# Banded attention: scores and maxima one tile ahead, exponentials before the copies of older tiles

## The diff under test

On TensorE, scores(0) come before the loop and iteration t does scores(t+1), transposes(t-1), values(t), mix(t-1). On VectorE maxima(0) come before the loop and iteration t finds maxima(t+1) after scaling t-1. On ScalarE iteration t makes exponentials(t), then copies the result of t-2 out, then copies probabilities(t-1). The instructions, their shapes and the buffers are the same. The helpers score, turn and mix hold the bodies that stood in TensorE's loop.

```diff
@@ TensorE
+                score(0)
                 for t in range(NT + 1):
-                    if t < NT:
-                        if t >= 2:
-                            pe.wait_ge(exp_done, t - 1)
...
+                    if t + 1 < NT:
+                        score(t + 1)
                     if t >= 1:
-                        u = t - 1
...
+                        turn(t - 1)
                     if t < NT:
                         values(t)
                     if t >= 1:
...
+                        mix(t - 1)
@@ VectorE
+                def found(t):
+
+                    dve.wait_ge(scored, 16 * (t + 1))
+                    dve.tensor_reduce(neg_max[:, t % 2, :], scores(t), AX.X, ALU.max, negate=True).then_inc(max_done, 1)
+
+                found(0)
                 for t in range(NT + 1):
...
                         dve.tensor_tensor(s[:, u % 2, :, :], s[:, u % 2, :, :], share, ALU.mult).then_inc(scaled, 1)
-                    if t < NT:
-                        dve.wait_ge(scored, 16 * (t + 1))
-                        dve.tensor_reduce(neg_max[:, t % 2, :], scores(t), AX.X, ALU.max, negate=True).then_inc(max_done, 1)
+                    if t + 1 < NT:
+
+                        if t >= 1:
+                            dve.wait_ge(exp_done, t)
+                        found(t + 1)
@@ ScalarE
                 for t in range(NT + 1):
+                    if t < NT:
+
+                        act.wait_ge(max_done, t + 1)
+                        if t >= 2:
+                            act.wait_ge(transposed, t - 1)
+                        for h in range(8):
+                            ins = act.activation(s[:, t % 2, h, :], scores(t)[:, h, :], ACT.Exp,
+                                                 bias=neg_max[:, t % 2, h:h + 1], accum_out=total[:, t % 2, h:h + 1])
+                        ins.then_inc(exp_done, 1)
+                    if t >= 2:
+                        u = t - 2
+                        act.wait_ge(mixed, u + 1)
+                        act.activation(o[:, :, P * u:P * (u + 1)], k.bank(7).rearrange("p (a b) -> p a b", a=4), ACT.Copy)\
+                            .then_inc(out_done, 1)
                     if t >= 1:
                         u = t - 1
                         act.wait_ge(transposed, u + 1)
...
                             .then_inc(copied_high, 1)
-                    if t < NT:
...
-                    if t >= 1:
-                        u = t - 1
-                        act.wait_ge(mixed, u + 1)
-                        act.activation(o[:, :, P * u:P * (u + 1)], k.bank(7).rearrange("p (a b) -> p a b", a=4), ACT.Copy)\
-                            .then_inc(out_done, 1)
+                act.wait_ge(mixed, NT)
+                act.activation(o[:, :, P * (NT - 1):P * NT], k.bank(7).rearrange("p (a b) -> p a b", a=4), ACT.Copy).then_inc(out_done, 1)
```

More of the change, by code:

```diff
@@ L1188, in values @@
                     pe.matmul(k.bank(4), k.xn_tile(t), wv, start=True, stop=True).then_inc(v_done, 1)
-                for t in range(NT + 1):
-                    if t < NT:
-                        if t >= 2:
-                            pe.wait_ge(exp_done, t - 1)
[L1194 to L1210, removed]
-                    if t >= 1:
-                        u = t - 1
[L1213 to L1220, removed]
@@ new lines, in score @@
+                def score(t):
+                    if t >= 2:
+                        pe.wait_ge(exp_done, t - 1)
+                    for half in range(2):
+                        pe.matmul(k.bank(2 * (t % 2) + half), ident[:, :], bands[:, min(t, 1), :, :], start=True, stop=False)
+                    for m in range(4):
+                        for r in range(2):
+                            for i in range(2):
+                                rows, place = slice(64 * i, 64 * i + 64), 4 * i + m
+                                q_half = queries[rows, m, P * t + 64 * r:P * t + 64 * r + 64]
+                                own = keys[rows, m, 64 + P * t:64 + P * (t + 1)]
+                                if r == 0:
+                                    pe.matmul(scores(t)[0:64, place, 0:64], q_half, own[:, 0:64], start=False, stop=False)
+                                    pe.matmul(scores(t)[0:64, place, 64:P], q_half, keys[rows, m, P * t:P * t + 64],
+                                              start=False, stop=(m == 3)).then_inc(scored, 1)
+                                else:
+                                    pe.matmul(scores(t)[64:P, place, :], q_half, own, start=False, stop=(m == 3))\
+                                        .then_inc(scored, 1)
@@ new lines, in turn, with mix @@
+                def turn(u):
+                    pe.wait_ge(scaled, u + 1)
+                    if u >= 1:
+                        pe.wait_ge(copied_low, u)
+                        pe.wait_ge(copied_high, u)
+                    for h in range(8):
+                        mm = pe.transpose(k.bank(5 + h // 4)[:, P * (h % 4):P * (h % 4 + 1)], s[:, u % 2, h, :],
+                                          k.mat("ident"))
+                    mm.then_inc(transposed, 1)
+                def mix(u):
+                    pe.wait_ge(copied_low, u + 1)
+                    pe.wait_ge(copied_high, u + 1)
+                    pe.wait_ge(v_copied, u + 1)
+                    pe.wait_ge(even_low, u + 1)
+                    if u >= 1:
+                        pe.wait_ge(even_high, u)
+                    else:
+                        pe.wait_ge(even_zeroed, 1)
+                    if u >= 1:
+                        pe.wait_ge(out_done, u)
+                    for m in range(4):
+                        for r in range(2):
+                            for i in range(2):
+                                h = 2 * m + i
+                                mm = pe.matmul(k.bank(7)[64 * i:64 * i + 64, P * m + 64 * r:P * m + 64 * r + 64],
+                                               (v_odd[:, u % 2, :] if r else v_even[:, u % 3, :])[:, 64 * h:64 * h + 64],
+                                               probs_t[:, u % 2, 4 * i + m, 64 * r:64 * r + 64],
+                                               start=True, stop=True)
+                    mm.then_inc(mixed, 1)
@@ L1298, in _ @@
                             .then_inc(out_done, 1)
+                    if t >= 1:
+                        u = t - 1
+                        act.wait_ge(transposed, u + 1)
+                        if u >= 2:
+                            act.wait_ge(mixed, u - 1)
+                        act.activation(probs_t[:, u % 2, 4:8, :].rearrange("p a b -> p (a b)"), k.bank(6), ACT.Copy)\
+                            .then_inc(copied_high, 1)
+                act.wait_ge(mixed, NT)
+                act.activation(o[:, :, P * (NT - 1):P * NT], k.bank(7).rearrange("p (a b) -> p a b", a=4), ACT.Copy).then_inc(out_done, 1)
 def gated_ffn(k, xn, w1, b1, w2, b2, z, hidden, loads):
```

## The computation

```python
def local_attention(q, k, v):          # per layer
    ...
    bk, bv = (look_around(bk), look_around(bv))      # own window of 64 keys and the one before
    ...
    sim = jnp.einsum('bhwid,bhwjd->bhwij', bq, bk)
    mask = (i < j) | (i > j + WINDOW) | (j == -1)
    sim = jnp.where(mask, -jnp.finfo(sim.dtype).max, sim)
    attn = jax.nn.softmax(sim, axis=-1)
    out = jnp.einsum('bhwij,bhwjd->bhwid', attn, bv)
    return out.reshape(b, h, n, d)
...
for l in range(DEPTH):                 # DEPTH = 2
    x = _layer(x, wqkv[l], q_scale[l], k_scale[l], wo[l], ln_g[l], ln_b[l], w1[l], b1[l], w2[l], b2[l])
```

## Baseline

| what | value |
|---|---|
| median of 3 runs | 3259.86 us (3256.57 to 3260.28) |
| profiled execution | 3253.9 us, span 3252.1 us |
| PE, DVE, ACT busy in the span | 2869.0, 2033.5, 1741.0 us |
| banded attention, first layer | maxima from 1074.6 us, stage ends by 1175 us |
| banded attention, second layer | ends by 1432 us, last exponential group at 1428.6 us |

### Profiler output for the unedited kernel

The page is one execution under the profiler, slowest core; times in us unless marked ns, Lnnn a source line. Parts: engine busy times, 40 slices in busy tenths (PEclk is TensorE's granted clock), DMA queues, the critical chain, the costliest instruction groups (busy, mean ns, idle before and its releaser), DMA issues. The chain is left out here.

```text
span 3252.1 us, 43690 instructions
## 1 busy us (share of the span) xinstructions
PE 2869.0 (88%) x15334; PEld 1310.0 (40%) x15334; DVE 2033.5 (63%) x3714; ACT 1741.0 (54%) x3498; POOL 340.9 (10%) x311
## 2 busy tenths in 40 slices
PE   6489999999989779878745999999999999969999
PEld 3222323223324444444223554545545455434444
DVE  4499999999918646744551767666676666732222
ACT  5226666666666645654412756566665665722222
POOL 0420000000004203310001100101001010003000
PEclk9779999999999999999976999999999999979999
DMA  0222010000001001000033101101011010042000
GB/s 22 90 39 30 10 22 1 1 1 1 1 22 52 2 27 52 2 8 10 1 94 72 40 11 29 40 1 40 11 30 40 1 40 1 1 129 53 1 1 13
DMA packets 70893, 84.69 MB, mean 26 GB/s; under 512 B 13674, under 2 KB 56084, under 8 KB 70164
## 3 DMA queue, kind: packets, MB, share of 16 engines
q1 hardware_dynamic: 65364, 74.56, 9.9%
q10 hardware_dynamic: 5312, 7.34, 0.7%
HBM read 52.23 MB, written 4.26 MB: 17 GB/s over the span
## 5 line engine op out<-in xcount | busy, mean ns | idle before, releaser
L960 DVE TENSOR_REDUCE tops<-psum 128x1 f32<-128x512 f32 x960 | 606.7, 684 | 61.6 <-PE psum L890 58.1
L936 ACT ACTIVATE probs_t<-psum 128x1024 f32<-128x1024 f32 x512 | 498.1, 1021 | 269.5 <-PE psum L917 269.2
L1876 ACT ACTIVATE probs<-psum,neg_max,unscale_l3a 128x512 f32<-128x512 f32 (+3 forms) x640 | 452.2, 713 | 114.6 <-DVE neg_max L1922 112.8
L1913 DVE TENSOR_REDUCE tops<-psum 128x1 f32<-128x512 f32 (+2 forms) x576 | 351.3, 619 | 164.7 <-PE psum L1767 161.6
L1794 PE MATMUL psum<-mats,probs 128*128 128x128 f32 x2176 | 336.1, 278 | 13.9 <-ACT probs L1876 4.7
L890 PE MATMUL psum<-ks_l1a,qs_l1a 96*128 96x512 bf16 x960 | 334.8, 388 | 3.7 <-DVE tops L960 3.7
L1794 PEld LDWEIGHTS psum<-mats,probs 128*128 128x128 f32 x2176 | 254.2, 141 | 177.9 <-issue 61.4
L1742 PE MATMUL psum<-probs_t,scratch 128*64 128x512 f32 (+3 forms) x1280 | 313.3, 555 | 4.9 <-ACT probs_t L1890 3.9
L917 PE MATMUL psum<-qs_l1a,ks_l1a 99*128 99x512 bf16 x1024 | 305.2, 381 | 0.9 <-ACT probs_t L936 0.4
L906 PE MATMUL psum<-probs_t,scratch 128*32 128x512 f32 x2048 | 272.7, 605 | 0.6 <-ACT probs_t L936 0.6
L1763 PE MATMUL psum<-scratch,q_parts 128*128 128x512 f16 (+3 forms) x640 | 225.8, 353 | 51.0 <-ACT probs L1876 35.7
(11 more groups left out here) (348 smaller groups left out, 4218.3 us busy)
## 6 DMA issues: line engine op xcount, KB each, us to landing
xpos<-in_const_xpos SPq DMA_DIRECT2D x8, 1024.0 KB
q_parts<-halves SPq DMA_DIRECT2D x128, 64.0 KB, 2.0
scratch<-halves SPq DMA_DIRECT2D x128, 64.0 KB, 2.0
k_low<-halves SPq DMA_DIRECT2D x128, 64.0 KB, 2.0
xe_l3f<-combine_dram SPq DMA_DIRECT2D x4, 2048.0 KB
w_l2f<-in_L_ffn_w ACTq DMA_DIRECT2D x2, 2048.0 KB, 12.0
up_l3f<-in_L_ffn_gate_upT SPq DMA_DIRECT2D x1, 4096.0 KB
qs_l1a<-pieces_dram SPq DMA_DIRECT2D x27, 128.0 KB
```

What stands on the lines that cost most here:

```text
L936: act.activation(probs_t[:, n % 4, :], k.psum[:, 2 * CH * (n % 2):2 * CH * (n % 2) + 2 * CH], ACT.Exp, scale=8.0 ** -0.5).then_inc(exped, 1)
L960: dve.tensor_reduce(tops[:, b % 2, m // NC, m % NC:m % NC + 1], ring_bank(e), AX.X, ALU.max)\
L1876: act.activation(probs[:, b % 2, n % 4, CH * j:CH * j + w], k.bank(c % S_BANKS, w), ACT.Exp, scale=unscale[:, h:h + 1], bias=neg_max[:, n ...
L1913: dve.tensor_reduce(tops[:, n % 2, j:j + 1], bank, AX.X, ALU.max).then_inc(part_max, 1)
```

## Expected

The prediction took a ring, no engine, to bound the banded attention, with TensorE the bound afterwards. A 4.85 us tile, 1.2 us less, over 30 tiles takes 36 us off 3259.9, giving 3224 us, between 3216 and 3237.

## Timing with the edit

Faster: a run takes 1.2% less time than it did.

| what | before | after |
|---|---|---|
| median (range; runs) | 3260.07 us (3256.57 to 3260.30; 4) | 3221.30 us (3217.89 to 3224.48; 4) |
| ratio | | 0.9878, 95% interval 0.9865 to 0.9891 |
| span of the profiled execution | 3252.1 us | 3222.7 us |
| steady tile of the banded attention | 6.06 us | 4.89 us |
| first maxima to last copy of probabilities, layer 1 | 98.06 us | 79.71 us |

The kernel became 1.2% faster, 38.8 us by the medians. The changed stage gave 18.35 us in the first layer and 17.99 us in the second, 36.3 us together. The two profiled spans differ by less, 29.4 us: the stretches that the diff doesn't touch were longer in the profiled execution of after (the stage began at 1078.86 us in place of 1074.58, 4.3 us later, and the stretches behind each layer took 1.2 and 1.5 us more), and that execution, at 3224.48 us, was the slowest of the four.

The account below looks back on a forecast made before the run.

Parts of the forecast that it names:

- a ring, and no engine, set the tile before: Banded attention before the change: exponentials, reciprocal and scaling, transposes, ScalarE's copy, next exponentials wait in turn; 6.06 us a tile.
- A tile of 4.85 us: Steady tile of the banded attention after the change, expected 1.2 us less than the 6.06 us before.
- 4.73 us of TensorE's work: TensorE's busy time in one banded attention tile, from 18.72 of 24 us busy and a 6.06 us tile.
- The term for the copy: VectorE's copy of the lower half of the probabilities, now behind maxima, costs up to 0.15 us of a tile.
- maxima that end about when the transposes do: Timing assumed on VectorE in the changed tile, behind the estimate of up to 0.15 us for its copy.
- TensorE should become the bound: Banded attention after the change: TensorE, at 4.73 us a tile, sets the pace; VectorE 3.92 and ScalarE 3.84 fit.
- the one forecast: New ring: copy of probabilities, mix, scores two tiles on, transposes, copy; its TensorE parts are nearly all TensorE's work.
- 15 tiles gained per layer: Banded attention, two layers: 30 tiles at 1.2 us give 36 us; filling and draining stay serial.
- The danger named: TensorE's clock falling to 0.75 without its gap: a tile of 6.3 us, kernel near 3268 us; slower had chance 0.03.

## Looking back

### Why the prediction was right

The main cause of the 38.8 us is that the banded attention was paced by a ring of instructions that wait for each other around the engines, not by a busy engine, and that the change takes ScalarE's copy of the old tile's probabilities out of that ring. It takes 1.17 us off every steady tile of 128 tokens: 6.06 us before, 4.89 us after. Before, exponentials, scaling, transposes and copy of one tile had to be over before the next tile's exponentials began, and TensorE stood idle 1.32 us in each. The two layers' stages became 18.35 and 17.99 us shorter, 36.3 us of the 38.8.

It takes both halves of the change. With scores and maxima ahead but ScalarE's old order the kernel took 3266.9 us against 3257.4 for the kernel before, ratio 1.0027 (1.0017 to 1.0036), with a tile of 6.28 us. With ScalarE's new order but scores and maxima as before it took 3345.4 us, ratio 1.0271. Each half alone costs time, both together gain 1.2%: the first leaves the ring and puts the scores (1.76 us from the exponentials to the transposes) where the reciprocal and the scaling stood (1.55 us), the second puts the scores behind a mix that waits for a copy standing after the exponentials.

The steps of the prediction:

- That a ring, and no engine, set the tile before, and that the copy ahead of the exponentials closed it: right, by the two half changes.
- A tile of 4.85 us, made of 4.73 us of TensorE's work and up to 0.15 us for the copy behind the maxima: measured 4.89 us. The term for the copy was too small. It rested on maxima that end about when the transposes do; measured, ScalarE's copy of the transposes starts at 1134.82 and VectorE's, behind the maxima, at 1135.05, 0.23 us later. With that copy shortened from 0.68 to 0.41 us the tile fell to 4.68 us, so TensorE's own work fits into 4.68 us and the wait for the copy is 0.21 us. The two misses, one down and one up, partly cancel; that 4.85 lies so near 4.89 is in part luck.
- "TensorE should become the bound": nearly. It is busy 94% of the stretch, but the tile goes by a new ring, and not quite the one forecast (copy, mix, scores, transposes, copy): VectorE's maxima stand where the transposes were expected. It runs maxima, copy of probabilities, mix, scores, next maxima. In the changed kernel maxima start at 1133.90, the copy at 1135.05, the mix at 1135.78, the band mask at 1137.09, the next maxima at 1138.79. With the copy shortened the mix starts 0.95 us after the values instead of 1.16, with no wait for the copy left.
- 15 tiles gained per layer, filling and draining unchanged, 18 us per layer: the sum was right (18.35 and 17.99), its parts were not. In the first layer the first two distances between maxima gained 2.98 and 2.51 us (2.59 and 3.56 against 5.57 and 6.07), since scores now run ahead while the pipeline fills; 13 steady ones gained 1.18 each, 15.3 us; and from the last maxima to the last copy of probabilities it took 10.00 us in place of 7.54, since there is one tile more left to drain. That is 5.5 + 15.3 - 2.5 = 18.3 us.
- The danger named, TensorE's clock falling once its gap is gone: it did not. The granted clock was 1.00, the full 2.4 GHz, in the stage before and after. It fell in the opposite case, with gaps of over 3 us (below).

The rest of the difference, 2.5 us between the stage's 36.3 and the medians' 38.8, is inside the spread of the runs (6.6 us in the changed kernel), and 13 later runs of the kernel before had a median of 3257.4 us, 2.7 us less. It isn't explained further.

### What to carry to other kernels

Find the ring: start at one instruction, follow who released whom until the same instruction of the next tile, and see which links are there only because an engine's program puts them in that order. A new order on one engine may pay only together with a new order on the others, so test such a change whole: here either half alone made the kernel slower. When the ring is broken, look for the next one before naming an engine as the bound; a short op that shares an in-order engine with a long one (the copy behind the maxima) can close it at 0.2 us above the busiest engine's own work.

### What the runs showed of the hardware

VectorE's scaling (two SBUF inputs) and GpSimd's copies of the values (SBUF to SBUF) now run at the same time and slow each other. In the kernel before, the scaling and the second copy, which stand apart there:

```profile
1133.62 1.22 DVE L1255 TENSOR_TENSOR s<-s,inv 128x1024 f32<-128x1024 f32 x1
...
1138.37 0.61 POOL L1178 COPY v_even<-v_odd 64x512 f32<-64x512 f32 x1
```

GpSimd's timeline of after:

```profile
1136.49 0.61 POOL L1174 COPY v_even<-v_odd 64x512 f32<-64x512 f32 x1 [2.73 <-issue]
1137.16 1.49 POOL L1178 COPY v_even<-v_odd 64x512 f32<-64x512 f32 x1
```

Before, the scaling took 1.22 us and both copies 0.61 us each, with VectorE idle beside them. After, the scaling that starts at 1136.51, just behind the first copy, takes 1.66 us, and the second copy, started under it, takes 1.49 us and ends 0.48 us after the scaling. The Trainium skill, "SBUF — State Buffer", section "Who interferes with whom", says that a VectorE instruction with two SBUF inputs contends with a GpSimd instruction that reads SBUF, that the pair of ports they share is an exclusive lock, and that the order of issue decides which of them blocks. The trace agrees on the order, and nearly on the size: the scaling starts 0.02 us behind a copy of 0.61 us and takes 0.44 us longer than before, where 0.59 us of the copy were left; the second copy takes 0.88 us longer, where 1.01 us of the scaling were left. It cost nothing here: VectorE still idles 0.62 us before the next maxima, and the reciprocal put in front of the scaling left the tile where it was.

TensorE's granted clock fell in the kernel where TensorE waited longest: with only ScalarE's order changed it was idle 3.48 us before one mix, and the 5 us that hold this mix and the next scores had a mean granted clock of 0.66; it was idle 3.24 us before the mix after it, and the 4.5 us that hold that one and its scores had 1.00. The tiles took 9.45 and 8.17 us. Gaps of 1.32 us (before) and 1.55 us (scores ahead alone) in every tile left it at 1.00. The Trainium skill, "TensorE: Matmul & The Clock Gate", section "What's actually happening", names 1.2 GHz as the state after idleness and 2.4 GHz as the busy one; these rows agree, if 0.66 is read as a mean over time at 1.2 GHz (0.5) and time at 2.4 GHz (1).

A reciprocal of 128x8 is shown with 0.19 us, but the copy behind it started 0.10 us after it, and only 0.06 us was added to the work up to the copy's end. An op's own duration overstates what it costs when the next one doesn't wait for it.
